# A two-layer perceiver kernel: the first cross-attention opened in another order

**Profiler page.** One profiled execution on the slowest core, in us unless ns is written; L12 is line 12 of the kernel. 1 busy time (PEld: TensorE's weight loads), 2 busy tenths in 40 slices (PEclk: granted clock), 3 DMA queues, 4 the chain that ended last, 5 costly groups with the idle time before them and its releaser, 6 DMA issues.

```text
span 266.7 us, 6353 instructions; the slowest of 8 cores (264.1 to 266.7 us)
## 1 busy us (share of the span) xinstructions
PE 240.4 (90%) x2693; PEld 185.1 (69%) x2693; DVE 159.8 (60%) x314; ACT 120.3 (45%) x200; POOL 67.2 (25%) x56
## 2 busy tenths in 40 slices
PE   0399989999998999898999998979989999999994
PEld 0395868988997654665555686968779887765552
DVE  2797899977862229764122558888886054465232
ACT  1164533546696557444041524744747332462210
POOL 1005727848342210000093000617270000000000
PEclk9999999999999999999999999999999999999999
DMA  5995789999615699331707960000099999970000
GB/s 90 263 341 172 177 262 256 235 240 235 201 49 170 193 296 317 140 128 57 294 1 211 279 252 2 2 2 2 4 238 301 330 337 339 347 280 0 2 0 10
DMA packets 9772, 47.05 MB, mean 176 GB/s; under 512 B 1552, under 2 KB 1936, under 8 KB 6800
## 3 DMA queue, kind: packets, MB, share of 16 engines
q1 hardware_dynamic: 9744, 46.65, 57.9%
HBM read 42.39 MB, written 0.07 MB: 159 GB/s over the span
## 4 chain that ended last, share of the span: by engine, by line
PE 67%; DVE 18%; issue 6%; ACT 6%; DMA 3%; SPq 0%; DVEq 0%; ACTq 0%
PE psA L1078 5%; PE psA L114 4%; PE psE L1643 3%; PE psE L92 3%; PE psF L74 3%; ACT workspace L247 3%; DMA raw<-in_ctx 3%; DVE workspace L1183 3%; PE psF L75 2%; PE psF L76 2%; PE psE L83 2%; PE psA L74 2%; PE psB L107 2%; PE psE L114 2%; PE psB L74 2%
## 5 line engine op out<-in xcount | busy, mean ns | idle before, releaser
L260 POOL TENSOR_TENSOR pl<-workspace,ph 128x1152 fp32r<-128x1152 f32 x6 | 16.0, 2674 | 39.4 <-ACT ph L254 39.4
L74 PE MATMUL psF<-ctx_hi,ph 128*128 128x258 f32 x68 | 20.5, 301 | 0.8 <-DVE pl L260 0.8
L75 PE MATMUL psF<-ctx_lo,ph 128*128 128x258 f32 x68 | 19.2, 283 | 0.0
L76 PE MATMUL psF<-ctx_hi,pl 128*128 128x258 f32 x68 | 19.2, 283 | 0.0
L247 ACT ACTIVATE turned<-turned 128x1024 f32<-128x1024 f32 x8 | 8.5, 1060 | 13.4 <-DVE turned L498 13.4
L1183 DVE TENSOR_REDUCE workspace<-workspace 128x128 f32<-128x1152 f32 x6 | 13.3, 2232 | 1.7 <-ACT workspace L1245 1.3
L74 PEld LDWEIGHTS psF<-ctx_hi,ph 128*128 128x128 f32 x68 | 12.8, 189 | 1.5 <-DVE pl L260 1.1
L1014 POOL TENSOR_TENSOR slot_b<-slot_b,workspace 128x2048 f32<-128x2048 f32 x1 | 4.6, 4585 | 36.6 <-DMA slot_b<-in_f_w 36.6
L487 DVE TENSOR_TENSOR workspace<-psA,workspace 128x1024 f32<-128x1024 f32 x10 | 11.9, 1218 | 3.0 <-PE psA L76 3.0
L75 PEld LDWEIGHTS psF<-ctx_lo,ph 128*128 128x128 f32 x68 | 12.9, 190 | 0.0
L76 PEld LDWEIGHTS psF<-ctx_hi,pl 128*128 128x128 f32 x68 | 12.8, 189 | 0.0
(11 more groups left out here) (460 smaller groups left out, 674.3 us busy)
## 6 DMA issues: line engine op xcount, KB each, us to landing
workspace<-workspace SPq DMA_DIRECT2D x32, 128.0 KB, 3.9
turned_e<-in_e SPq DMA_DIRECT2D x3, 768.0 KB, 9.3
probs_e<-in_e SPq DMA_DIRECT2D x3, 768.0 KB, 17.7
rows_e<-in_e SPq DMA_DIRECT2D x3, 768.0 KB, 22.9
slot_b<-in_f_w SPq DMA_DIRECT2D x2, 1024.0 KB, 8.1
probs_h<-in_f_h SPq DMA_DIRECT2D x2, 1024.0 KB, 9.2
rows_h<-in_f_h SPq DMA_DIRECT2D x2, 1024.0 KB, 15.3
weights_e<-in_e SPq DMA_DIRECT2D x2, 768.0 KB, 13.0
```

What stands on the lines that cost most here:

```text
L74: pe.matmul(out, lh, rh, start=start, stop=False)
L75: pe.matmul(out, lh, rl, start=False, stop=False)
L76: return pe.matmul(out, ll, rh, start=False, stop=stop)
L260: engine.tensor_tensor(w.pl[e % 2][:, 0:w.tiles, :], pr, w.ph[e % 2][:, 0:w.tiles, :].bitcast(F32), ALU.subtract).then_inc(w.rested, 1)
```

**Old kernel.**

- time, median of 3 runs: 267.64 us (267.36 to 268.7)
- the profiled execution: its time, span of its slowest core: 268.49 us, 266.7 us
- spans of the 8 cores: 264.1 to 266.7 us
- granted TensorE clock, every core: 0.999 to 1.000
- busy over the span: PE, DVE, ACT, POOL: 90%, 60%, 45%, 25%
- 0 to 10 us: PE, DVE, ACT busy: 0.00, 2.93, 1.48 us
- 22 to 44 us: PE, DVE busy: 20.95, 19.81 us
- DMA over the span: 47.05 MB, mean 176 GB/s

**Computes.**

```python
def layer_norm(x, g, b):
    mu = jnp.mean(x, axis=-1, keepdims=True)
    var = jnp.mean(jnp.square(x - mu), axis=-1, keepdims=True)
    return (x - mu) * jax.lax.rsqrt(var + EPS) * g + b

def apply_rope(x, cos, sin):
    x1, x2 = (x[..., :d2], x[..., d2:])
    return jnp.concatenate([x1 * cos - x2 * sin, x2 * cos + x1 * sin], axis=-1)

# _L0_xattn_ref: 16 heads of 64; latents = _layernorm(x), context = ctx_1024
lat = layer_norm(latents, ln_lat_g, ln_lat_b)
ctx = layer_norm(context, ln_ctx_g, ln_ctx_b)
q = (lat @ Wq)                     # split in heads
k, v = jnp.split(ctx @ Wkv, 2, axis=-1)
k = apply_rope(k, cos, sin)
attn = softmax(clip(einsum('bhnd,bhsd->bhns', q, k) * DHEAD ** (-0.5), -11.0, 11.0))
out = einsum('bhns,bhsd->bhnd', attn, v)
x = x + out @ Wo + bo
# then: differential self-attention, ternary FFN, cross-attention, self-attention, 32 experts
```

**Modification.** Nothing in the arithmetic of the layers changes except where the gain and shift of the normed x are applied.

- x and the tables are issued from ScalarE's queue, ahead of ScalarE's other work. SyncE issues the context, the first half of the key weights, sine, cosine, the query weights, the second half of the key weights, the value weights and then the row table, which holds one row in place of three.
- VectorE norms x before it touches the context. Its gain and shift are applied by ScalarE as it copies the turned x out of PSUM.
- The split of the first quarter of the key weights goes from VectorE to GpSimd, and the high part of round 1 to ScalarE. The norm of tiles 4 to 7 is broken up around the split of round 1.
- TensorE turns x first. The turn of round 3 is placed inside the first keys of pair 0. The keys of pair 0 are announced by halves, VectorE multiplies each half by sine and cosine as it comes, and two of the four swaps of pair 0 are issued from ScalarE's queue. The addition of pair 0 comes ahead of VectorE's copy of the query blocks, and the keys of pair 2 are split around the turn of the queries.
- The `keep_clock` runs of 10, 6 and 3 become 4, 10 and 1.

The diff, with unchanged stretches and the preparation of the tables cut:

```diff
     return slice((1 + 2 * r) * P, (3 + 2 * r) * P)
+def cross0_swap(engine, k, j, quads):
+    c = k.c0
+    for quad in quads:
+        to, of = 32 * quad, 32 * (quad ^ 1)
+        engine.dma_start(c.kr[j % 2][to:to + 32, :], c.ks[j % 2][of:of + 32, :]).then_inc(c.swapped[j % 2], 16)
+
+
 def cross0_sync(sp, k):
     c, i = k.c0, k.i
     for part in range(4):
         tiles = slice(part * 2, part * 2 + 2)
         sp.dma_start(k.raw[:, tiles, :], i.ctx.rearrange("(p k) d -> p k d", k=KT)[:, tiles, :]).then_inc(c.landed[part], 16)
-    sp.dma_start(k.tables[:, :], i.tables).then_inc(k.tables_loaded, 16)
-    sp.dma_start(k.x[:, :], i.x).then_inc(k.x_loaded, 16)
-    for part, done in enumerate((c.early_loaded, k.stream.loaded["a"])):
+
+    def key_weights(part, done):
         cols = slice(part * HALF, part * HALF + HALF)
         sp.dma_start(k.stream.at("wk0", KD)[:, :, cols], i.wk0.rearrange("p (k n) -> p k n", k=KD)[:, :, cols]).then_inc(done, 16)
+
+    key_weights(0, c.early_loaded)
+    sp.dma_start(c.sin, i.sin).then_inc(c.angles_loaded, 16)
+    sp.dma_start(c.cos, i.cos).then_inc(c.angles_loaded, 16)
     k.stream.next += 1
+    k.stream.load(sp)
+    key_weights(1, k.stream.loaded["a"])
+    k.stream.load(sp)
     sp.dma_start(k.rows0[:, :, :], i.rows0).then_inc(k.rows0_loaded, 16)
-    sp.dma_start(c.cos, i.cos).then_inc(c.angles_loaded, 16)
-    sp.dma_start(c.sin, i.sin).then_inc(c.angles_loaded, 16)
-    k.stream.load(sp, 2)
     for j in range(PAIRS):
         sp.wait_ge(c.sined, j + 1)
-        for quad in range(4):
-            to, of = 32 * quad, 32 * (quad ^ 1)
-            sp.dma_start(c.kr[j % 2][to:to + 32, :], c.ks[j % 2][of:of + 32, :]).then_inc(c.swapped[j % 2], 16)
+        cross0_swap(sp, k, j, range(2) if j == 0 else range(4))
         if j == 1:
             sp.dma_start(k.ctx_rows[:, :, :], i.ctx_rows).then_inc(k.ctx_rows_loaded[0], 16)
             sp.dma_start(k.mask8[:, :], i.mask).then_inc(k.mask_loaded[0], 16)
...
     pool.wait_ge(k.zeroed, 1)
     pool.affine_select(out=k.ident[:, :], in_=k.ident[:, :], compare_op=ALU.not_equal, fill=1.0, base=0, pattern=[[-1, P]],
                        channel_multiplier=1).then_inc(k.constants, 1)
+    pool.wait_ge(c.wk_hi, 1)
+    cross0_weights_lo(pool, k, 0)
     pool.wait_ge(c.turned_lo, CTX0_ROUNDS)
     for u in range(1, PAIRS // 2):
         pool.wait_ge(c.wk_hi, 1 + u // 2)
...
         v.scalar_tensor_tensor(out=c.var[:, t], in0=c.sq[:, t], scalar=1.0 / D, in1=c.dif2[:, t], op0=ALU.mult,
                                op1=ALU.add).then_inc(c.var_ready, 1)
-    def normed_rows(part):
+    def deviations_inverted(part):
         t = parts[part]
         v.wait_ge(c.std_ready, part + 1)
         chain(v.reciprocal(c.rstd[:, t], c.std[:, t]))
-        for u in range(t.start, t.stop):
+
+    def normed_rows(tiles):
+        for u in tiles:
             v.tensor_scalar(k.raw[:, u, :], k.raw[:, u, :], c.mean[:, u:u + 1], c.rstd[:, u:u + 1], ALU.subtract,
                             ALU.mult).then_inc(c.normed, 1)
     def parts_of_round(r):
-        v.wait_ge(c.gained, r + 1)
-        chain(v.tensor_copy(k.hiT[:, :, round_cols(r)], k.gainedT[r % 2]))
+        if r == 1:
+            v.wait_ge(c.gained, 3)
+        else:
+            v.wait_ge(c.gained, 1 if r == 0 else r + 2)
+            chain(v.tensor_copy(k.hiT[:, :, round_cols(r)], k.gainedT[r % 2]))
         v.tensor_tensor(k.loT[:, :, round_cols(r)], k.gainedT[r % 2], k.hiT[:, :, round_cols(r)].bitcast(F32),
                         ALU.subtract).then_inc(c.turned_lo, 1)
+    v.wait_ge(k.x_loaded, 16)
+    norm_stats(v, chain, q.n, k.x[:, :])
+    norm_plain(v, chain, q.n, k.x[:, :], k.y[:, :])
     statistics(0)
-    normed_rows(0)
+    deviations_inverted(0)
+    normed_rows(range(0, 4))
     statistics(1)
     parts_of_round(0)
-    normed_rows(1)
-    v.wait_ge(k.x_loaded, 16)
-    norm_stats(v, chain, q.n, k.x[:, :])
+    deviations_inverted(1)
+    normed_rows(range(4, 6))
     parts_of_round(1)
-    v.wait_ge(c.wk_hi, 1)
-    cross0_weights_lo(v, k, 0)
-    v.wait_ge(k.rows0_loaded, 16)
-    norm_gained(v, chain, q.n, k.x[:, :], k.y[:, :], k.rows0[:, 0, :], k.rows0[:, 1, :])
+    normed_rows(range(6, 8))
     parts_of_round(2)
     parts_of_round(3)
-    norm_copy(v, q.n, k.psD, k.yT[:, :, :])
     def multiply(j):
-        v.wait_ge(c.keys, j + 1)
+        v.wait_ge(c.keys, j + 2)
         need(v, c.scored, j - AHEAD0 + 1)
-        if j == 0:
-            v.wait_ge(c.angles_loaded, 32)
-            v.wait_ge(c.signed, 1)
         for to, by, done in ((c.ks[j % 2], c.sin, c.sined), (c.kc[j % AHEAD0], c.cos, c.multiplied)):
             if j in (1, 3):
                 for half in range(2):
...
                 last = v.tensor_tensor(to, k.psA[:, :], by, ALU.mult)
             last.then_inc(done, 1)
+    def multiply_first():
+        for half in range(2):
+            part = slice(half * HALF, half * HALF + HALF)
+            v.wait_ge(c.keys, half + 1)
+            v.wait_ge(c.signed, half + 1)
+            last = v.tensor_tensor(c.ks[0][:, part], keys0_half(k, 0, half), c.sin[:, part], ALU.mult)
+            if half == 1:
+                last.then_inc(c.sined, 1)
+            last = v.tensor_tensor(c.kc[0][:, part], keys0_half(k, 0, half), c.cos[:, part], ALU.mult)
+        last.then_inc(c.multiplied, 1)
+
     def rope(j):
         v.wait_ge(c.swapped[j % 2], 16 + (j // 2 + 1) * 64)
         v.wait_ge(c.multiplied, j + 1)
...
         v.tensor_scalar(c.pr.rearrange("p t (h n) -> p h t n", h=2), k.psB[:, :].rearrange("p (h t n) -> p h t n", h=2, t=KT),
                         CLIP, -CLIP, ALU.min, ALU.max).then_inc(c.clipped, 1)
-    multiply(0)
+    v.wait_ge(c.angles_loaded, 32)
+    multiply_first()
     multiply(1)
+    rope(0)
     query_blocks(v, k, q)
-    rope(0)
     multiply(2)
     for j in range(PAIRS + 2):
         if j >= 2:
...
         if j < PAIRS:
             weigh_rest(v, w, c.pr, j)
-    chain(v.tensor_tensor(k.x[:, :], k.x[:, :], k.rows0[:, 2, :], ALU.add))
+    v.wait_ge(k.rows0_loaded, 16)
+    chain(v.tensor_tensor(k.x[:, :], k.x[:, :], k.rows0[:, 0, :], ALU.add))
     fold_vector(v, chain, k, c.fold, k.psE)
 def cross0_scalar(a, k):
     c, q, w = k.c0, k.q0, k.c0.w
+    a.dma_start(k.x[:, :], k.i.x).then_inc(k.x_loaded, 16)
+    a.dma_start(k.tables[:, :], k.i.tables).then_inc(k.tables_loaded, 16)
     def deviations(part):
         t = slice(part * KT // 2, (part + 1) * KT // 2)
...
                                 bias=k.table("b0")[:, d:d + 1])
         last.then_inc(c.gained, 1)
+    norm_root(a, q.n, 1.0 + EPS, EPS * EPS)
     deviations(0)
     a.wait_ge(k.tables_loaded, 16)
+    a.wait_ge(q.n.turned, q.n.nth_turned)
+    for d in range(KD):
+        last = a.activation(k.yT[:, d, :], k.psD[:, d * N:(d + 1) * N], ACT.Identity, scale=k.table("gl0")[:, d:d + 1],
+                            bias=k.table("bl0")[:, d:d + 1])
+    last.then_inc(q.n.copied, 1)
     gain(0)
+    gain(1)
     deviations(1)
-    gain(1)
-    norm_root(a, q.n, 1.0 + EPS, EPS * EPS)
     weights_hi(0)
+    a.wait_ge(c.gained, 2)
+    a.activation(k.hiT[:, :, round_cols(1)], k.gainedT[1], ACT.Copy).then_inc(c.gained, 1)
     gain(2)
     gain(3)
+
+    a.wait_ge(c.angles_loaded, 32)
+    for half in range(2):
+        for quad in (1, 3):
+            rows, cols = slice(32 * quad, 32 * quad + 32), slice(half * HALF, half * HALF + HALF)
+            last = a.activation(c.sin[rows, cols], c.sin[rows, cols], ACT.Copy, scale=-1.0)
+        last.then_inc(c.signed, 1)
+    a.wait_ge(c.sined, 1)
+    cross0_swap(a, k, 0, range(2, 4))
     weights_hi(1)
-
-    a.wait_ge(c.angles_loaded, 32)
-    for quad in (1, 3):
-        rows = slice(32 * quad, 32 * quad + 32)
-        last = a.activation(c.sin[rows, :], c.sin[rows, :], ACT.Copy, scale=-1.0)
-    last.then_inc(c.signed, 1)
     query_scale(a, k, q)
     for part in range(2):
         tiles = slice(part * KT // 2, (part + 1) * KT // 2)
...
 def cross0_tensor(pe, k):
     c, q, w = k.c0, k.q0, k.c0.w
     pe.wait_ge(k.constants, 1)
-    for r in range(CTX0_ROUNDS):
+    norm_turn(pe, k, q.n, k.y, k.psD)
+
+    def context_turn(r):
         for t in range(2):
             pe.wait_ge(c.normed, 2 * r + t + 1)
             for d in range(KD):
                 last = pe.transpose(round_bank(k, r)[:, d, t * P:(t + 1) * P], k.raw[:, 2 * r + t, d * P:(d + 1) * P], k.ident[:, :])
         last.then_inc(c.turned, 1)
-        if r == 1:
-            keep_clock(pe, k, k.psE, 10)
-        if r == CTX0_ROUNDS - 1:
-            keep_clock(pe, k, k.psE, 6)
+
+    keep_clock(pe, k, k.psE, 4)
+    context_turn(0)
+    context_turn(1)
+    keep_clock(pe, k, k.psE, 10)
+    context_turn(2)
+    keep_clock(pe, k, k.psE, 1)
     def keys(j, halves=range(2)):
         need(pe, c.multiplied, max(0, j - 1) if j <= AHEAD0 + 1 else j)
         if j == 1:
-            pe.wait_ge(c.gained, 3 + halves.start)
+            pe.wait_ge(c.gained, 4 + halves.start)
```

(16 more changed lines are left out.)

**Forecast.** A chain through all engines in the opening was taken to set the end: 2.6 us sooner at the first clip, less 0.3 to 0.8 us for later context, net about 2.2, giving 265.4 us, 8 in 10 between 263.8 and 267.3.

**Outcome.** The kernel now needs 0.68% more time.

| | before | after |
|---|---|---|
| median time, 11 runs each | 268.46 us | 270.47 us |
| ratio of the times, 95% interval | | 1.0068 (1.0042 to 1.0094) |
| spans of the 8 cores in the profiled execution | 264.1 to 266.7 us | 265.7 to 268.7 us |
| mean of those 8 spans | 265.40 us | 266.74 us |

The change makes the kernel slower by 0.7%, where 265.4 us and a gain were forecast. The medians are over all 11 runs; the ratio and every later comparison leave out runs in which a die was disturbed (2 before, 1 after).

The account below looks back on a forecast made before the run.

Parts of the forecast that it names:

- The first step that failed: Opening, VectorE: work on x leaves the stretch between context part 2 and the keys; no cost given for taking x first.
- Its one debit: Opening loads: x and tables (178 KB) share the wire, so the second context part lands 0.3 to 0.8 us later.
- Its strongest way to the other side: Opening: x and tables hold context back 1.7 us, VectorE waits for x, TensorE's clock lower; 268.8 us; slower by over 0.5%: 0.09.
- The second step that failed: Opening chain up to the first clip: clip starts at 30.5 to 30.7 us instead of 33.21, 2.6 us sooner.
- the forecast gain of 2.2: Whole kernel: 2.6 us sooner at the first clip against context landing 0.3 to 0.8 us later, net about 2.2 us.
- first key matmul: Opening, TensorE: starts at 16.9 us, some 1.8 us sooner, limited by ScalarE's weight copy and GpSimd's slower subtraction.
- sine product of pair 0 ends: Opening, VectorE: pair 0 multiplied by halves, so the sine product ends at 22.4 us instead of 24.8.
- addition of pair 0 starts: Opening, VectorE, after the swap: starts near 26 us instead of 29.15.
- The swap was to land under the multiplication of pair 1: Opening, pair 0: swap through two queues lands during the multiplication of pair 1, which takes 2.5 us.
- the multiplication of pair 2 forecast for 28.2: Opening, VectorE: pair 2's keys, split round the query turn, come near 28.0 us; multiplication starts at 28.2 instead of 30.94.
- A lower clock from the thinner filler: Opening, TensorE: thinner filler leaves a lower clock when the keys start; part of the 268.8 us case, no separate size.
- What the first clip gains or loses does reach the end: Behind the opening: TensorE is full (10.00 of 10 us), no long transfer waits, so the first clip's gain should reach the end.

Follow-up runs that it names:

- the first runs: Four single edits to the changed kernel: context first on VectorE, 1.0038; four swaps from SyncE, 1.0047; query blocks ahead, 1.0059; x first in SyncE's queue, 1.0082.

**Why the prediction was wrong.**

**The main cause.** The opening waits for its first transfers and then works off a chain, and the change made that chain start later. The statistics of the first four context tiles ended at 8.69 us on the mean core, against 6.94 before. From there to the first clip the mean core took 24.33 us against 24.80, and from the first clip to the end 233.72 against 233.66. So 1.75 us of later start less 0.47 us of shorter chain make the measured 1.3 us, 0.5% of the span of the mean core; the time of the slowest rose by 0.7% (0.4 to 0.9%). Two things make the start late, and runs separate them:
- The second queue. The second part of the context landed 0.59 us later than before in the two profiled executions. With x and the tables issued from ScalarE's queue and nothing else changed, the kernel before rose by 0.88 us in mean span. With the context first on VectorE in both, taking x and the tables back behind the context moved the end of the statistics from 8.33 to 6.46 us, and the mean span from 0.76 to 0.19 us above the kernel before. Over eight profiled executions the second part of the context landed at 6.73 us with the second queue and at 5.81 without. The Trainium skill, "DMA: Bandwidth & Descriptors", section "Queues, rings and completion order", says that the queues of SyncE and ScalarE each have a ring on the same 16 engines, and that an engine takes turns between rings packet by packet. By that rule a second queue adds no bandwidth and its bytes come out of the first queue's; these runs agree with it, although the trace does not show the turns themselves.
- x ahead of the context in VectorE's program. From the landing of the second context part to the end of the statistics the mean core took 2.02 us in place of 0.86. With the context first and the transfers left as changed it took 0.81, and the mean span fell by 0.56 us. On the slowest core VectorE idled 6.57 us until x came at 8.14, between the first context part (7.61) and the second (8.63), and then normed x until 9.56.

**The first step that failed: the norm of x was put ahead of the context at no price.** The prediction counted what leaves VectorE behind the context, but charged nothing for the same work in front of it. It cost 1.16 us on the mean core. Its one debit, 0.3 to 0.8 us for x and the tables on the wire that they share with the context, was near: 0.59 us in the compared executions, 0.9 over all. Its strongest way to the other side, at 268.8 us with a chance of 0.09 for any loss over 0.5%, named both, and it missed that this is the likely case. Its rows are of the slowest core alone, and that hid the cost. There VectorE waited 3.57 us for the second context part until 8.09 us, and the context moved at 106 GB/s from 5 to 8 us; the other seven cores moved 152 to 328 GB/s in that window, and six of the eight took that part by 5.52 us. One of them (core 1 of the kernel before):

```profile
5.24 1.41 DVE L433 BATCH_NORM_STATS2 c_stats<-raw 128x6 f32<-128x256 f32 x4 [3.67 <-DMA raw<-in_ctx]
```

The mean of the eight ended its statistics at 6.94, where the slowest ended at 8.88. After the change x itself was taken at 4.53 to 8.14 us, as late as the context was before, so on most cores its 1.4 us could not pass under the wait for the context.

**The second step that failed: the chain behind the statistics was to be 2.6 us shorter.** It was 0.47 us shorter on the mean core, so of the 3.5 us between the forecast gain of 2.2 and the measured loss of 1.28 at the first clip, this is the larger part, 2.1 us. From one stage to the next, on the slowest core of each kernel and counted from the end of its statistics:

| stage | before, us | after, us | sooner | forecast |
|---|---|---|---|---|
| first key matmul | 9.84 | 8.53 | 1.3 | 1.8 |
| VectorE's last split of the context ends | 12.88 | 12.15 | 0.7 | 1.6 |
| sine product of pair 0 ends | 15.9 | 14.65 | 1.3 | 2.4 |
| addition of pair 0 starts | 20.27 | 19.86 | 0.4 | 3.1 |
| first clip | 24.33 | 24.07 | 0.3 | 2.6 |

**The first key matmul.** A gain of 1.8 us was forecast for taking work out of VectorE. Counted from the end of the statistics it came 8.62 us later on the mean core in place of 10.17, a gain of 1.55. Of that, 1.3 us are the shorter program; the rest is that two cores of the kernel before had stood 3.8 and 3.9 us for the tables, which now come earlier. That step was right in mechanism and somewhat too large, and the late start took it away: 17.31 us in place of 17.11. The next step kept only half: VectorE's last two splits each waited for ScalarE (0.34 and 0.47 us), to which work had been moved.

**The swap was to land under the multiplication of pair 1, and did not.** From the end of the sine product to the addition the forecast has 3.6 us; the kernel before took 4.3, and the changed one 5.2. VectorE waited 2.06 us for the swap, where it had waited 0.19. The forecast start of the addition, 26 us, was 28.83 on the mean core. With all four pieces from SyncE again the last landed 4.4 to 4.8 us after the sine product on seven cores, the wait was 1.30 to 1.65 us, and the mean span 0.52 us lower. But two queues are not late by themselves: with the copy of the query blocks put ahead of the addition, and the pieces issued from two queues as changed, the last landed after 4.1 to 4.3 us on seven cores, as in the kernel before. The late swaps go with an 8 KB instruction packet, which falls 2.5 us after the sine product in the changed kernel, in the middle of the swap, and outside the swap with the copy ahead and in the kernel before. That it is the cause is not shown; with all four parts taken back a swap was late on two cores (5.4 and 5.6 us) without one.

**The order behind the swap was not priced at all.** The copy of the query blocks went behind that addition, so VectorE idled through the wait and then made the copy on the path, with the scores waiting for it. Putting it back ahead of the addition made the stretch to the first clip 0.71 us shorter (23.62 us; 0.6 on cores without a stall) and the mean span 0.70 us lower. Had the addition started at 26 us, the copy would have been done by 28.0 (an estimate from its 0.6 us and the addition's 1.35), just ahead of the multiplication of pair 2 forecast for 28.2; behind a late addition it lay on the path. The copy first and the swaps from SyncE do not add: with both, the stretch was 23.3 to 23.5 us on cores without a stall, as with the copy alone. VectorE then waited 1.4 us for the turned queries from TensorE, for which the forecast had no term. So order alone gives some 0.9 of the 2.6 us (23.45 in place of 24.35 on cores without a stall), and the rest showed in no run.

**The clock.** A lower clock from the thinner filler was named, without a price of its own. In the kernel before, 1 of 232 core spans beside the first runs had a mean clock under 0.997; in the changed kernel it was 6 of 80, averaging 268.15 us against 266.50 for the rest, and one of them was the slowest core in 2 of 10 executions. Those six raise the mean span by only 0.12 us. In the profiled execution core 6 waited 3.60 us for the swap. Its windows (stretch; busy time of PE, PEld, DVE, ACT, POOL; granted clock; DMA share; GB/s):

```profile
28.00:30.00 2.00, 0.80 (x4) 0.33 (x2) 0.39 (x1) 1.20 (x1) 2.00 (x4) 1.00 0.79 221
30.00:32.00 2.00, 0.51 (x32) 0.51 (x36) 2.00 (x3) 0.00 (x0) 2.00 (x3) 1.00 0.07 18
32.00:34.00 2.00, 2.00 (x49) 1.69 (x40) 2.00 (x3) 0.00 (x0) 2.00 (x4) 0.60 0.17 41
34.00:36.00 2.00, 2.00 (x6) 1.52 (x6) 1.96 (x2) 1.10 (x2) 0.00 (x0) 0.54 0.84 191
```

TensorE was busy 0.80 and 0.51 us in the two stretches from 28 us on, and its clock was 0.60 and 0.54 in the two behind them. So a stall here can cost twice, but it is the smaller part of the loss. The Trainium skill, "TensorE: Matmul & The Clock Gate", Part 1, describes a gate that halves the clock after idle time; by that rule the fall behind the gap is what one expects, and the trace agrees.

**What held.** What the first clip gains or loses does reach the end: 1.28 us there, 1.34 us at the end of the mean core.

**Whether the rest of the change is worth something.** With four parts taken back (context first, x and tables behind it in SyncE's queue, four swaps from SyncE, query blocks first) the mean span was 0.25 us below the kernel before, with errors of 0.18 and 0.16, and the ratio 1.0032 (0.9990 to 1.0074). The cores whose clock did not fall were 1.06 us shorter than before, but 19 of 80 had a lower clock, and one of these was the slowest in 8 of 10 executions. The one of them that was profiled had waited for the tables (3.2 us) and for the key weights (2.1 us) and fell to half clock. So a shorter chain uncovered the next transfer in the queue.

**What stays open.** How the later start divides exactly: x's place is 1.2 us by the traces and 0.56 by the mean span, the queue 0.6 to 0.9; the spans have errors of 0.1 to 0.2 us each, the kernel after was timed apart from the other runs, and the landing times of one execution scatter over several us. What delays the last piece of the swap is not shown either. Whether a fuller filler before the first keys would have kept the clock was not tried, nor was the new order of the later loads alone.

**What to carry to other kernels.**

When eight cores start by loading, read the first landing times on every core before you hide work under a wait: the slowest core's idle time is not room that the others have. Work moved to the front of an engine's program is not gone: give it a price there too. The small transfer that went on a second queue here was paid for by the large one beside it. An engine that runs in order should not take first what need not come first. When a chain gets shorter, ask which transfer it will meet next, and put work that is ready in front of a wait, not behind it.

**What the runs showed of the hardware that was not expected.**

- 64 KB issued at 0.75 us from the second queue were taken at 4.53 to 8.14 us on the eight cores of one execution. As the first transfer of SyncE's queue they were taken at 3.02 to 4.57 us, and then the statistics of the context ended at 8.93 us on the mean core.
- Four pieces of 128 KB, two from each of two queues, landed 4.1 to 4.3 us after the product that they move in one run and 5.1 to 5.2 in the changed kernel, on seven of eight cores each, with the same transfers in the same order. In the late case an 8 KB instruction packet started 2.5 us after the product. From one queue it was 4.3 us without such a packet in between and 4.4 to 4.8 with one.
- During an idle stretch of 3.4 us TensorE's granted clock went from 1.00 to 0.50, the lower of its two levels (1.2 of 2.4 GHz), some 2 us after the engine's last matmul. It was back at 1.00 only some 7 us later, while TensorE was busy for most of that time.
